# A graph layer on one core: v of tile 0 ahead of M's product, a new order of the first group's helpers, and two low parts of W's sums in group 1's softmax

### What is the reference?

```python
output = x @ weight
alpha = (x @ wq) @ (x @ wk).T
alpha = max(alpha, 0) * (adj != 0)
alpha = softmax(alpha, axis=1)
y = layernorm(x + alpha @ output)
```

### What does the change do?

The first tiles of x are loaded one by one (tile 2 by both queues, ahead of tile 3). The four units of v of tile 0 are done before M's product, between the turning of wq's blocks, and the first logits go over chunks of z in the outer loop, each chunk waiting for its own low part. In the first step GpSimd waits for M's summed blocks (m_added) before the low parts of group 1's columns; VectorE turns these columns before it splits M; ScalarE's list is put in a new order. The low parts of W's sums 2 and 3 move from the first step to group 1's softmax on VectorE, where turn_half(2) moves to the end. Two of the 16 idle products at the start are dropped.

```diff
-        FIRST_UNITS = ((1, 0), (1, 1), (2, 0), (2, 1), (3, 0), (3, 1), (1, 2), (2, 2), (3, 2), (1, 3), (2, 3), (3, 3))
-        TURN_WQ_AFTER = (3, 2)
+        FIRST_UNITS = ((1, 0), (1, 1), (2, 0), (2, 1), (3, 0), (3, 1), (1, 2), (2, 2), (3, 2), (0, 0), (0, 1),
+                       (0, 2), (1, 3), (2, 3), (3, 3), (0, 3))
+
+        TURN_WQ_AFTER = {(0, 0): (0, 1), (0, 1): (2, 3)}
...
-            load_tiles(queue, quadrants, 1, 1, x_tile1_loaded)
+            load_tile(queue, quadrants, 1)
             load_w(queue, quadrants, 0)
+            load_tile(queue, quadrants, 2)
...
             load_front(sp, (0, 1))
-            load_tiles(sp, range(C), 2, 3, x_tiles23_loaded)
+            load_tile(sp, range(C), 3)
             load_w(sp, range(C), 1)
             load_quads(wk_quads[:, 0:C], wk_cols[0], wk_loaded[0])
-            load_tiles(sp, range(C), 0, 0, x_tile0_loaded)
+            load_tile(sp, range(C), 0)
...
+            def first_logits():
+                pe.wait_ge(m_kept, H)
+                for c in range(C):
+                    pe.wait_ge(first_z_low, c + 1)
+                    for r in range(R):
...
-            idle_products(16)
+            idle_products(14)
...
             def first_step():
+                pe.wait_ge(v_low, R)
                 for i in range(C):
-                    if i > 0:
-                        pe.wait_ge(v_low, i)
...
-                pe.wait_ge(first_z_low, 1)
-                v_tile(0, 0, FIRST_V_BANK)
-                logits_of(0, 0, first=True)
+                first_logits()
...
                 if first:                                     (ScalarE)
-                    m_sums_part(0)
-                    first_z_part(0)
-                    m_sums_part(1)
-                    first_z_part(1)
-                    first_z_part(2)
+
                     turn_part(0)
                     turn_part(1)
+                    first_z_part(0)
+                    t_parts(T_ORDER[0:1])
+                    m_sums_part(0)
+                    t_parts(T_ORDER[1:2])
+                    first_z_part(1)
+                    t_parts(T_ORDER[2:4])
+                    m_sums_part(1)
+                    first_z_part(2)
                     first_z_part(3)
-                    v_part(g, FIRST_TILES[3], 3)
-                    t_parts(T_ORDER[0:2])
                     keep(g + 1, 0, 1)
-                    t_parts(T_ORDER[2:3])
...
             wk_part(3)                                        (VectorE)
-            tile_part(0, 3)
+            turn_half(0, 0, True)
+            turn_half(0, 1, True)
+            v_part(0, FIRST_TILES[3], 3)
             for j in range(C - 1):
                 m_part(j)
...
                 v_part(1, 1)
+                w_sum_part(2)
+                w_sum_part(3)
                 softmax(1, False)
                 blocks_part(1)
                 v_part(1, 2)
-                turn_half(2, 0)
-                turn_half(2, 1)
                 v_part(1, 3)
                 turn_links(2, 1, 0)
                 add_up(2, 0, 2, 0)
+                turn_half(2, 0)
+                turn_half(2, 1)
...
-                for k in range(H):
-                    m_sums_part(k)
-                turn_half(0, 0, True)
                 first_z_part(0)
-                turn_half(0, 1, True)
+                m_sums_part(0)
                 for i in range(1, C - 1):
                     first_z_part(i)
-                w_sum_part(2)
                 first_z_part(C - 1)
                 turn_links(0, 0, 0)
-                w_sum_part(3)
-                v_part(0, FIRST_TILES[3], 3)
+                m_sums_part(1)
...
                 if first:                                     (GpSimd)
-                    for i in (0, 1, 2):
+
+                    pool.wait_ge(m_added, 4 * H)
+                    turn_lows()
+                    for i in range(R):
                         add_t(g + 1, i, first)
-                    for i in T_ORDER[0:3]:
+                    for i in T_ORDER:
                         t_part(g + 1, i)
-                    add_t(g + 1, 3, first)
-                    t_part(g + 1, 3)
                     return
```

More of the change, by code:

```diff
@@ L108, in gnn_layer @@
         adj_loaded = [sem("adj_loaded0"), sem("adj_loaded1")]
-        x_tile1_loaded, x_tiles23_loaded, x_tile0_loaded = sem("x_tile1_loaded"), sem("x_tiles23_loaded"), sem("x_tile0_loaded")
+        x_tile_loaded = [sem(f"x_tile_loaded{r}") for r in range(R)]
         w_loaded = [sem(f"w_loaded{h}") for h in range(2)]
@@ L244, in gnn_layer, with load_tile @@
                    raw_logits[:, 2:4].rearrange("p r s n -> p (r s n)"), attended[0][:], attended[1][:]]
-        def load_tiles(queue, quadrants, first, last, loaded):
-            blocks_of = slice(first * C, (last + 1) * C)
+        def load_tile(queue, quadrants, r):
+            blocks_of = slice(r * C, (r + 1) * C)
             for q in quadrants:
-                queue.dma_start(x_quads[q * Q:(q + 1) * Q, blocks_of], x_cols[0, q, :, blocks_of]).then_inc(loaded, 16)
+                queue.dma_start(x_quads[q * Q:(q + 1) * Q, blocks_of], x_cols[0, q, :, blocks_of]).then_inc(x_tile_loaded[r], 16)
         def load_w(queue, quadrants, h):
@@ L388, in z_product, with v_tile @@
                 mm.then_inc(z_done, 1)
-            def v_tile(slot, r, banks=V_BANK):
-                split_product(two_rows(product[banks[r]][:]), lambda c, s: xT[:, slot, c, s, r * P:(r + 1) * P],
+            def v_tile(slot, r):
+                split_product(two_rows(product[V_BANK[r]][:]), lambda c, s: xT[:, slot, c, s, r * P:(r + 1) * P],
                               w_rows_of).then_inc(v_ready, 1)
@@ L405, in v_product, with logits_of @@
                 mm.then_inc(v_done, 1)
-            def logits_of(g, slot, first=False, tiles=range(R)):
+            def first_logits():
[3 more added lines that the diff above has]
+                    for r in range(R):
+                        rows = slice(r * P, (r + 1) * P)
+                        nc.tensor.matmul(raw_logits[:, r], zT[:, c, HIGH, rows], xT[:, 0, c, :, rows],
+                                         start=(c == 0 and r % H == 0), stop=False, skip_group_check=True)
+                        mm = nc.tensor.matmul(raw_logits[:, r, HIGH], zT[:, c, LOW, rows], xT[:, 0, c, HIGH, rows],
+                                              start=False, stop=(c == C - 1), skip_group_check=True)
+                mm.then_inc(logits_ready, 1)
+            def logits_of(g, slot, tiles=range(R)):
                 for r in tiles:
[L409 to L413, removed]
+                    if r % H == 0:
                         pe.wait_ge(z_low, 2 * (g - 1) + r // H + 1)
@@ L474, in _ @@
             pe.wait_ge(blocks_cleared, 1)
-            idle_products(16)
+            idle_products(14)
             for r, c in FIRST_UNITS:
                 if c == 0:
-                    pe.wait_ge(tile_low, r)
+                    pe.wait_ge(tile_low, FIRST_TILES.index(r) + 1)
                 if c < H:
@@ L486, in _ @@
                     mm.then_inc(v_ready, 1)
-                if (r, c) == TURN_WQ_AFTER:
+                if (r, c) in TURN_WQ_AFTER:
                     pe.wait_ge(identity_ready, 2)
-                    for j in range(C):
+                    for j in TURN_WQ_AFTER[r, c]:
                         turn_wq(j)
@@ L495, in _ @@
                               lambda c, s: wqT[:, c, s, :]).then_inc(m_ready, 1)
-            pe.wait_ge(tile_low, R)
             def first_left(c, i, s):
@@ L696, in _ @@
             w_part(3)
-            for n in range(3):
-                w_sum_part(n)
+            tile_part(0, 3)
+            w_sum_part(0)
+            w_sum_part(1)
             wq_part(0)
             wk_part(0)
-            for j in range(1, C):
-                wq_part(j)
+            wq_part(1)
+            w_sum_part(2)
+            wq_part(2)
+            wq_part(3)
             v_part(0, FIRST_TILES[0], 0)
@@ L705, in _ @@
             wk_part(1)
-            v_part(0, FIRST_TILES[1], 1)
-            v_part(0, FIRST_TILES[2], 2)
+            for n in range(1, R):
+                v_part(0, FIRST_TILES[n], n)
             wk_part(2)
             wk_part(3)
-            tile_part(0, 3)
             for j in range(H):
@@ L830, in step @@
                 blocks_part(g)
-                if first:
-                    t_parts(T_ORDER[3:4])
                 if second:
@@ L854, in turn, with turn_tile @@
                                     src.rearrange("p k (b c) -> p b k c", c=Q)[:, h * H:(h + 1) * H]).then_inc(turned, 1)
-            def turn_tile(r, loaded):
-                dve.wait_ge(loaded, 16 * C)
+            def turn_tile(r):
+                dve.wait_ge(x_tile_loaded[r], 16 * C)
                 nc.vector.transpose(tileT[:, r].rearrange("p b (k a) -> p b k a", a=Q),
@@ L1055, in blocks_part, with turn_half @@
                                             ALU.subtract).then_inc(blocks_low, 1)
```

(28 more changed lines are left out.)

### Where does the old version spend its time?

How to read it: one execution, slowest core, us unless ns; L and a number is a source line. 1 busy time by engine, 2 the same in 40 slices (tenths; PEclk the granted TensorE clock), 3 DMA queues, 4 the chain that set the end, 5 groups by cost and what they waited for, 6 DMA issues and landing times.

```text
span 460.2 us, 9293 instructions
## 1 busy us (share of the span) xinstructions
PE 449.6 (98%) x3343; PEld 429.3 (93%) x3343; DVE 336.9 (73%) x618; ACT 263.1 (57%) x443; POOL 327.2 (71%) x292
## 2 busy tenths in 40 slices
PE   7999999999999999999999999999999999999994
PEld 5788998999999999999999999999999999999983
DVE  4889798767768677676877677677667767765676
ACT  4645444766573746657374756648375664837352
POOL 1203979788879697787959778796977878797213
PEclk9999999999999999999999999999999999999998
DMA  8943341586270736427082633608173450502204
GB/s 203 249 119 78 107 90 27 144 220 209 49 230 10 189 100 147 139 61 218 6 213 72 177 108 76 205 5 240 44 182 103 89 195 1 180 4 93 91 1 183
DMA packets 72806, 55.88 MB, mean 121 GB/s; under 512 B 20560, under 2 KB 55376, under 8 KB 72784
## 3 DMA queue, kind: packets, MB, share of 16 engines
q1 hardware_dynamic: 72336, 55.20, 43.6%
q10 hardware_dynamic: 448, 0.39, 0.3%
HBM read 38.80 MB, written 16.78 MB: 121 GB/s over the span
## 4 chain that ended last, share of the span: by engine, by line
PE 92%; POOL 3%; SPq 2%; DMA 1%; DVE 0%; ACT 0%; issue 0%; POOLq 0%; DVEq 0%
PE product L366 60%; PE attended L366 9%; PE attended L456 9%; PE raw_logits L419 9%; PE raw_logits L421 3%; DMA x_sb<-in_L_gnn_wq 1%; PE raw_logits L366 1%; POOL xT L1259 1%; SPq L249 1%; POOL t_raw L1306 1%; SPq L253 1%; SPq L286 0%; PE attended L439 0%; POOL t_split L1310 0%; PE attended L464 0%
## 5 line engine op out<-in xcount | busy, mean ns | idle before, releaser
L1259 POOL TENSOR_TENSOR xT<-halfT,xT 128x1024 fp32r<-128x1024 f32 x30 | 72.1, 2430 | 62.1 <-ACT xT L602 62.1
L366 PE MATMUL product<-w_split,xT 128*128 128x256 f32 (+1 forms) x624 | 98.1, 307 | 1.2 <-DVE xT L865 1.2
L1310 POOL TENSOR_TENSOR t_split<-t_raw,t_split 128x512 fp32r<-128x512 f32 x60 | 77.2, 1299 | 29.1 <-ACT t_split L660 29.1
L366 PEld LDWEIGHTS product<-w_split,xT 128*128 128x128 f32 x624 | 86.1, 190 | 6.9 <-DVE xT L865 1.6
L366 PE MATMUL product<-t_split,m_split 128*128 128x256 f32 x720 | 91.2, 283 | 0.5 <-POOL t_split L1310 0.5
L366 PEld LDWEIGHTS product<-t_split,m_split 128*128 128x128 f32 x720 | 89.4, 192 | 1.9 <-issue 0.6
L366 PE MATMUL product<-xT,m_split 128*128 128x256 f32 (+1 forms) x588 | 80.7, 292 | 0.0
L366 PEld LDWEIGHTS product<-xT,m_split 128*128 128x128 f32 x588 | 76.9, 191 | 3.2
L981 DVE TENSOR_TENSOR x_sb<-attended,x_sb 128x512 f32<-128x512 f32 x60 | 39.7, 683 | 34.2 <-PE attended L456 34.0
L419 PE MATMUL raw_logits<-xT,zT 128*128 128x256 f32 x256 | 61.0, 329 | 0.0
L421 PE MATMUL raw_logits<-xT,zT 128*128 128x128 f32 x256 | 57.0, 223 | 0.0
(11 more groups left out here) (106 smaller groups left out, 722.7 us busy)
## 6 DMA issues: line engine op xcount, KB each, us to landing
x_sb<-in_x SPq DMA_DIRECT2D x16, 1024.0 KB, 5.0
x_quads<-in_x SPq DMA_DIRECT2D x60, 256.0 KB, 4.5
out<-x_sb SPq DMA_DIRECT2D x15, 1024.0 KB, 4.5
adj_sb<-in_adj SPq DMA_DIRECT2D x128, 16.0 KB, 1.8
t_raw<-in_L_gnn_wk SPq DMA_DIRECT2D x16, 64.0 KB, 3.7
x_sb<-in_L_gnn_wq SPq DMA_DIRECT2D x2, 512.0 KB, 5.7
out<-x_sb SPq DMA_DIRECT2D x4, 256.0 KB, 2.0
x_sb<-in_L_gnn_weight SPq DMA_DIRECT2D x6, 128.0 KB, 4.0
```

The costliest lines, as they stand in the source:

```text
L366: mm = nc.tensor.matmul(bank, stationary(c, s), moving(c, t), start=(starts and c == 0 and s == t), stop=(c == last and s == LOW), skip_gr ...
L1259: nc.gpsimd.tensor_tensor(xT[:, slot, h * H:(h + 1) * H, LOW, :], halfT[:, h], xT[:, slot, h * H:(h + 1) * H, HIGH, :].bitcast(F32), ALU.s ...
L1310: nc.gpsimd.tensor_tensor(t_split[:, i, :, LOW, :], t_raw[:, i], t_split[:, i, :, HIGH, :].bitcast(F32), ALU.subtract).then_inc(t_low, 1)
```

### How fast was the old version?

| what | before |
|---|---|
| time, median of 3 runs | 462.14 us (462.05 to 462.64) |
| profiled execution, its own time | 462.2 us |
| its span | 460.2 us |
| PE (TensorE) busy | 449.6 us, 98% |
| DVE (VectorE) busy | 336.9 us, 73% |
| ACT (ScalarE) busy | 263.1 us, 57% |
| POOL (GpSimd) busy | 327.2 us, 71% |

### What did the forecast say?

The prediction took TensorE, busy 98% of the span, as the bound, so only its waits counted. It summed 462.1 + 5.0 (1 us gain already inside) + 3 - 0.5 to a stated 469.8 us, range 465.5 to 474.

### What happened to the run time?

New time over old: 1.0323, so slower.

The changed kernel takes 477.15 us (median of 6 runs, 475.92 to 478.11) against 462.08 us of the kernel before (6 runs, 461.99 to 462.64). The ratio is 1.0323, with a 95% interval of 1.0312 to 1.0334. The forecast was 469.8 us with a range of 465.5 to 474: slower was right, and the loss is about twice as large.

A forecast was written before the change was run, and what follows sets the result against it.

The forecast's parts named there:

- The gains: At the start: part of TensorE's 1.2 us wait for x's low part and its 0.7 us wait for wq go, 1 us.
- The wait of 0.5 us for t_split: TensorE's wait for t_split gets shorter, subtracted as 0.5 us in the sum.
- The first stall: First logits wait for z chunks behind GpSimd's t blocks; group 1 starts at 53.8 instead of 48.8, 5.0 us net.
- The late loads: SyncE's wait for four W sums delays adjacency, links and the copy for group 2's product 4: 3 us, 0.5 to 5.
- The other side: First step: t blocks before 43 us and late loads hidden leave only gains, 460.8 us; chance of faster 0.05.

### Why was the prediction right in its direction and wrong in its size?

The main cause of the measured outcome: two of W's four low sums were moved to group 1's softmax, and SyncE waits for all four of them before it issues three loads, two of which have nothing to do with W. Those two, the columns of x for group 3 and the adjacency of group 2, so landed at about 91.8 and 93 us, and TensorE stood still for 7.3 us before product 4 of group 2 and ran at half clock behind it. With those two loads put ahead of the wait alone, the kernel took 468.37 us instead of 477.15, against 462.35 of the kernel before; with the two sums put back in the first step alone it took 467.67. The second cause is ScalarE's order in the first step: t casts that depend on GpSimd stand before the casts of z that the first logits need, and TensorE waits 4.1 us for these. With that order put right alone it took 469.75 us. With both put right it took 461.34 us, and nothing of the loss is left.

Point by point:

- *The gains (about 1 us from the waits for x and wq).* Right. The wait for x fell from 1.2 to 0.9 us, that of 0.7 us for wq is gone, and the first logits start 1.12 us earlier. The wait of 0.5 us for t_split, taken off as a term of its own, is gone as well.
- *The first stall (group 1 starts 5.0 us late, at 53.8).* The path was right, from M's sums over GpSimd's t blocks (t_raw) and ScalarE's order to chunk 1 of z, which was there at 49.05 us where 49.5 to 50.5 had been forecast. That the size was right too (5.48 us late, at 54.28) is in part luck. Chunks 2 and 3 of z were to be late again; they were not waited for, because the matmuls behind the first wait ran at 1.2 GHz (0.52 us for one that takes 0.34) and so hid that. With the wait filled by idle products group 1 started at 52.81, 4.0 us late: without the clock the forecast was 1 us too high, and the clock, which it left out, added 1.5.
- *The late loads (3 us of stall, 0.5 to 5).* This is the step that failed: the chain was the right one, from the W sums over SyncE's queue, VectorE's turns of the adjacency (the links) and of the columns (the halves) and ScalarE's casts to the copy that product 4 needs, but the term was mis-sized; it measured 7.3 us. The forecast took eight adjacency issues at the pace of a free queue, half of 8.65 us. Behind the 2 MB that were issued in the same breath, the first adjacency issue alone took 2.75 us (the median is 0.43), the columns' four issues 3.29 us instead of 1.91, and VectorE could start on the links only at 93.16, 12.8 us after SyncE's release at 80.4. The columns, whose landing the forecast did not price at all, took 7.3 to 8.8 us from issue to landing, against 3.4 to 5.6 in the kernel before. The Trainium skill says of this, under "DMA: Bandwidth & Descriptors", "Queues, rings and completion order", that SyncE and ScalarE each own one row of rings and that on each DMA engine descriptors are consumed in ring order; the trace agrees, as 16 KB loads took up to 7.0 us to land behind the large ones, against a median of 1.8 over the whole execution.
- *The clock.* Not in the sum at all. Each wait was priced at its length, but the products behind it took longer: 2.1 us from product 4 to product 3 of group 2, and 1.5 us at the first logits. With idle products in both waits, which left 0.5 and 0.6 us of waiting, the kernel took 473.79 us instead of 477.15. The Trainium skill's page "TensorE: Matmul & The Clock Gate" says under "What's actually happening" that the throttled state is the default and that activity releases it; the trace agrees: the granted clock was 0.50 behind both waits and 1.00 with the waits filled.
- *The total.* The terms of the forecast add up to 469.6 us, not to the 469.8 that it gives. The span grew by 14.3 us where they have 7.5. Of the 6.8 us between, to within rounding, 4.3 are the longer second wait (7.3 for 3), 2.1 the clock behind it and 0.5 the first stall.
- *The other side (t blocks before 43 us and the loads hidden, so that only the gains remain: 460.8 us).* It did not happen: the second t block was done at 44.92 us. With ScalarE's order and SyncE's loads put right the kernel took 461.34 us, close to that number, though by another way, as the t blocks were then not needed so early.

### What carries over to other kernels?

When a producer is moved to a later place, look up everything that waits for its semaphore, in the queue of the loads too, and everything that stands behind that wait in the same program: a load that does not need the moved work must go ahead of the wait. In an engine's list, put what the bottleneck engine waits for next ahead of work that depends on a third engine. Price a wait of TensorE by its length plus what the products behind it lose to the clock, which was 1.5 us behind a wait of 4.1 us and 2.1 us behind one of 7.3 us here.

### What did the runs show of the hardware?

- A wait of 2.15 us, in the run without GpSimd's wait for M's sums, was followed at once by 256-column matmuls of 0.52 us instead of 0.34; filling the waits of 4.1 and 7.3 us with useless products made the kernel faster, by 0.86 points of the ratio or 4.0 us (3.4 us between the medians).
- Without GpSimd's wait for M's sums, VectorE's subtraction of 128x256 float32 with two SBUF operands went from 0.42 to 2.62, 1.84 and 1.51 us while GpSimd worked on SBUF, and with one operand in PSUM it stayed at 0.42. The Trainium skill's page "SBUF — State Buffer", section "SBUF: two separate sides", describes a port pair that the two engines share as an exclusive lock; these rows agree with it, for this form of instruction.
- A DMA issue on SyncE is not of fixed length: 0.43 us is the median of the adjacency's issues in that stretch, 2.75 us that of the first one behind 2 MB.
